# Attention and feed forward as one program, with the first eight products of batch 0 behind the last exponential

### Which function is being tuned?

```python
def attn(x, Wq, bq, Wk, bk, Wv, bv, Wo, bo):          # x: (16, 512, 256)
    q, k, v = (split_heads(x @ W + b) for W, b in ((Wq, bq), (Wk, bk), (Wv, bv)))
    rel = (pos[None, :] - pos[None, :].T)             # ALiBi bias
    scores = einsum('bhqd,bhkd->bhqk', q, k) / sqrt(16) + (slopes * rel)[None]
    ctx = einsum('bhqk,bhkd->bhqd', softmax(scores), v)
    return merge_heads(ctx) @ Wo + bo

def ffn(x, Wr, W1, b1, W2, b2):                       # W1[7]: (256, 1024), W2[7]: (1024, 256)
    gate = softmax(x @ Wr.T)[:, 7:8]
    return (gelu(x @ W1[7] + b1[7]) @ W2[7] + b2[7]) * gate

x = layernorm(x + attn(x, ...))
x = layernorm(x + ffn(x, ...))
```

### Which lines change?

`attention` and `feed_forward` become one function, `layers`, with one block and no barrier between. The feed forward's large tiles are laid over attention's (`over`), its PSUM tiles are attention's banks. Its weights are loaded in slot 14 and split on DVE in slot 15; the router's weights and the first batch's rows (`wr`, `yt`) are turned through `ps_side` in slot 15. Attention's slots end at 15. What lay in slots 16 to 18 is put at places between the first products of batches 0 and 1 (`ASIDE`, read by DVE at `READ_BEHIND`). The eight first products of batch 0 stand behind the last product of the probabilities and the values; they use four banks, and their router products follow them.

```diff
@@ the places of the pieces
-        ... (51, "proj", 2), (55, "nm", 0), (59, "proj", 3), (63, "cb", 1))
+        ... (51, "proj", 2), (55, "nm", 0), (59, "proj", 3), (63, "cb", 1),
+        (3, "wr", 0), (35, "yt", 0), (43, "yt", 1))
-FIRST, LAST = -1, BATCH + 2
+FIRST, LAST = -1, BATCH - 1
+ASIDE = {(-1, 1): ("wo", 0, BATCH), (-1, 3): ("wo", 1, BATCH), (-1, 5): ("ct", 0, BATCH), (-1, 6): ("ct", 1, BATCH),
+         (-1, 7): ("ct", 2, BATCH), (0, 0): ("ct", 3, BATCH), (0, 1): ("cb", 0, BATCH), (0, 2): ("cb", 1, BATCH),
+         (0, 4): ("wo", 0, BATCH + 1), (0, 5): ("wo", 1, BATCH + 1)}
+READ_BEHIND = {(-1, 1): (-1, 0), (-1, 3): (-1, 2), (-1, 5): (-1, 4), (-1, 6): (-1, 5), (-1, 7): (-1, 6)}
+SPLIT_WEIGHTS_AT = {26: 0, 28: 1, 37: 2, 41: 3}
@@ tiles
+        w1_raw = over("w1_raw", [P, CH, HIDDEN], "q_parts")
+        w1 = over("w1", [P, 2, CH, HIDDEN], "qs0", F32R)
...
+        ps_1 = [ps_max[0][:, i, :] for i in range(2)]
+        ps_2 = [ps_max[1][:, i, :].rearrange("p (a d) -> p a d", a=2) for i in range(2)]
+        ps_begin = ps_1 + [ps_max[1][:, i, :] for i in range(2)]
@@ SP: slot
+                if s == BATCH - 2:
+                    sync.dma_start(w1_raw[:], w1_view).then_inc(w1_in, 16)
+                    sync.dma_start(w2_raw[:], w2_view).then_inc(w2_in, 16)
...
+                if s == BATCH - 1:
+                    sync.wait_ge(y_saved, 16 * (s - 3))
+                    sync.wait_ge(xt_low, 2 * BATCH)
+                    sync.dma_start(y_turn[0][:], y_view[0]).then_inc(y_turn_in[0], 16)
+                    sync.dma_start(y_turn[1][:], y_view[1]).then_inc(y_turn_in[1], 16)
...
@@ PE
             slots(pe, slot)
+            probs_times_values(BATCH - 1, (BATCH - 1) % 2, 15)
+            def f_slot(s, e, has_n, has_f):
+                begin = isinstance(s, int) and s < 0
+                if has_n and not begin:
+                    turn_rows(s + 1, e, 0)
+                    turn_rows(s + 1, e, 1)
+                if has_f:
+                    second_product(s, e, 0)
+                    second_product(s, e, 1)
+                for i in range(HC):
+                    if has_n:
+                        first_product(s + 1, i)
+                        if i % 2 == 0 and not begin:
+                            router(s + 1, i // 2)
+                    if has_f:
+                        for half in SECOND_BEHIND[i]:
+                            second_product(s, e, half)
+                    for kind, j, at in asides(s, i):
+                        fill(kind, j, at)
+                if begin:
+                    for t in range(TILES):
+                        router(0, t)
@@ ACT: read
+                if kind == "yt":
+                    nc.scalar.activation(yt_hi[:, i], ps_side[:], ACT.Copy).then_inc(yt_high, 1)
@@ DVE: slot 15
+                    if s == LAST and u in SPLIT_WEIGHTS_AT:
+                        split_weight(SPLIT_WEIGHTS_AT[u])
@@ DVE: f_slot (the layer norms of batches 13 to 15)
+                if begin:
+                    normalise(0, BATCH - 3)
+                    normalise(1, BATCH - 3)
+                    dve.wait_ge(exp_full, BATCH * STEPS)
...
+                    for kind, j, at in reads_behind(s, i):
+                        read(kind, j, at, 0)
+                    if begin and i == 6:
+                        statistics(0, BATCH)
+                        statistics(1, BATCH)
...
@@ build
-    attention(nc, io, y1, q_parts, k_parts, rows)
-    feed_forward(nc, io, y1, out)
+    layers(nc, io, y1, out, q_parts, k_parts, rows)
```

More of the change, by code:

```diff
@@ L67, in uses_of @@
 def uses_of(s):
-    return [(u, kind, i) for u, kind, i in USES if within(s, *PRESENT[(kind, i) if kind == "nm" else kind])]
+    if s >= BATCH:
+        return [(0, kind, i) for kind, i, at in ASIDE.values() if at == s]
+    return [(u, kind, i) for u, kind, i in sorted(USES) if within(s, *PRESENT[(kind, i) if kind == "nm" else kind])]
 def used(s, kind, i):
@@ new lines, in layers @@
+        h_lo = [over("h_lo0", [P, HC, SEQ], "ks1", F32R), over("h_lo1", [P, HC, SEQ], "q_parts", F32R)]
+        act_out = over("act_out", [P, 4, SEQ], "vals0")
+        f_out = over("f_out", [P, 2, TILES, DIM], "vals1")
+        f_res, f_normed = f_out[:, 0], f_out[:, 1]
+        yt_hi, yt_lo = xt_hi, xt_lo
+        y_turn = [over("rows_to_turn0", [P, TILES, DIM], "xt"), sb("rows_to_turn1", [P, TILES, DIM])]
+        y_res = [sb(f"residual_rows{i}", [P, TILES, DIM]) for i in range(2)]
+        ffn = sb("ffn", [P, TILES, DIM])
@@ new lines, in layers @@
+        wr_raw = sb("wr_raw", [EXPERTS, DIM])
+        wr = sb("wr", [P, CH, 2, EXPERTS], F32R)
+        b1_raw = sb("b1_raw", [HC, P])
+        b1 = sb("b1", [P, HC])
+        b2 = sb("b2", [P, DIM])
+        top = sb("top", [P, TILES])
+        logits = sb("logits", [P, TILES, EXPERTS])
+        shifted = sb("shifted", [P, TILES, EXPERTS])
+        expd = sb("expd", [P, TILES, EXPERTS])
+        total = sb("total", [P, TILES])
+        f_inv = sb("f_inv", [P, TILES])
+        gate = [sb(f"gate{i}", [P, TILES]) for i in range(2)]
@@ new lines, in layers @@
+        b2_in = sem("b2_in")
+        w1_in = sem("w1_in")
+        yt_high = sem("yt_high")
+        w2_in = sem("w2_in")
+        wr_high = sem("wr_high")
+        w1_high = sem("w1_high")
+        w1_low = sem("w1_low")
+        w2_high = sem("w2_high")
+        w2_low = sem("w2_low")
+        y_turn_in = [sem(f"y_turn_in{i}") for i in range(2)]
+        y_res_in = [sem(f"y_res_in{i}") for i in range(2)]
+        t_full = sem("t_full")
+        t_high = sem("t_high")
+        t_read = sem("t_read")
@@ new lines, in layers @@
+        r_full = sem("r_full")
+        r_step = sem("r_step")
+        r_exp = sem("r_exp")
+        f1_full = sem("f1_full")
+        f1_act = sem("f1_act")
+        h_high = sem("h_high")
+        h_low = [sem(f"h_low{i}") for i in range(2)]
+        f2_full = sem("f2_full")
+        f2_read = sem("f2_read")
+        gated = sem("gated")
+        f_ln_stats = sem("f_ln_stats")
+        f_ln_moments = sem("f_ln_moments")
+        f_pool_through = sem("f_pool_through")
+        f_dve_through = sem("f_dve_through")
@@ L228, in slots, with f_slots, asides, reads_behind @@
                 slot(s, s % 2)
+        def f_slots(eng, f_slot):
+            f_slot(-1, 1, True, False)
+            f_slot(0, 0, True, True)
+            with eng.Fori(0, (BATCH - 2) // 2) as pair:
+                f_slot(Linear(pair, 2, 1), 1, True, True)
+                f_slot(Linear(pair, 2, 2), 0, True, True)
+            f_slot(BATCH - 1, 1, False, True)
+        def asides(s, i):
+            return [ASIDE[(s, i)]] if isinstance(s, int) and (s, i) in ASIDE else []
+        def reads_behind(s, i):
+            if not isinstance(s, int):
+                return []
+            return [use for at, use in ASIDE.items() if READ_BEHIND.get(at, at) == (s, i)]
         def has_a(s):
@@ L354, in _, with f_store @@
             slots(sync, slot)
-            sync.wait_ge(y_saved, BATCH * 16)
+            def f_slot(s, e, has_n, has_f):
+                if isinstance(s, int) and s < 0:
+                    return
+                if has_n:
+                    if not (isinstance(s, int) and s == 0):
+                        sync.wait_ge(gated, count(s * TILES))
+                        sync.dma_start(y_res[1 - e][:], y_view[count(s + 1)]).then_inc(y_res_in[1 - e], 16)
+                    sync.wait_ge(t_full, count(s * CH + CH))
+                    sync.dma_start(y_turn[1 - e][:], y_view[count(s + 3) % BATCH]).then_inc(y_turn_in[1 - e], 16)
+                if isinstance(s, int) and s == 0:
+                    keep(BATCH - 2)
+                    keep(BATCH - 1)
+                    sync.wait_ge(y_saved, BATCH * 16)
+                else:
+                    f_store(s - 1)
+            sync.wait_ge(side_full, used(BATCH - 1, "yt", 1))
+            sync.dma_start(y_turn[0][:], y_view[2]).then_inc(y_turn_in[0], 16)
+            sync.wait_ge(side_read, used(BATCH, "wo", 1))
+            sync.dma_start(x_res[:], x_view[BATCH - 1]).then_inc(xres_in, 16)
+            keep(BATCH - 3)
+            def f_store(w):
+                sync.wait_ge(f_ln_done, count(w + 1))
+                sync.dma_start(out_view[count(w)], f_normed[:]).then_inc(out_saved, 16)
+            f_slots(sync, f_slot)
+            f_store(BATCH - 1)
+            sync.wait_ge(out_saved, BATCH * 16)
         @block.tensor
@@ L449, in fill @@
                         last = nc.tensor.transpose(ps_side[:, g * P:(g + 1) * P], ctx_t[:, ((s - 1) * GROUPS + g) % KEPT, i * P:(i + 1) * P], ident[:])
+                if kind == "wr":
+                    pe.wait_ge(f_const_in, 16 * 2)
+                    for c in range(CH):
+                        nc.tensor.transpose(ps_side[:, c * EXPERTS:(c + 1) * EXPERTS], wr_raw[:, c * P:(c + 1) * P], ident[0:EXPERTS, 0:EXPERTS])
+                    last = nc.tensor.transpose(ps_side[:, CH * EXPERTS:CH * EXPERTS + HC], b1_raw[:], ident[0:HC, 0:HC])
```

(195 more changed lines are left out.)

395 lines of the change are left out of this document (75 added, 320 removed).

### What did one profiled run look like?

The page is one execution under the profiler, slowest core; times in us unless marked ns, Lnnn a source line. Parts: engine busy times, 40 slices in busy tenths (PEclk is TensorE's granted clock), DMA queues, the critical chain, the costliest instruction groups (busy, mean ns, idle before and its releaser), DMA issues. The chain is left out here.

```text
span 1425.5 us, 23483 instructions
## 1 busy us (share of the span) xinstructions
PE 1352.2 (95%) x8455; PEld 822.9 (58%) x8455; DVE 1070.8 (75%) x1681; ACT 834.8 (59%) x1492; POOL 169.2 (12%) x153
## 2 busy tenths in 40 slices
PE   4899999999999999999999999984799999999997
PEld 3434444444444444444444444323699999999997
DVE  5778888888988888888888888713556566565665
ACT  2277777777777777777777777760333333333331
POOL 0000000100000001001000010011322222222221
PEclk8699999999999999999999999975799999999999
DMA  6947447366374573773754645001411212112120
GB/s 189 151 96 121 113 122 121 108 150 120 105 150 94 131 135 101 139 127 99 149 117 114 130 96 99 18 15 62 151 46 52 81 44 88 44 55 77 44 88 30
DMA packets 102052, 141.54 MB, mean 99 GB/s; under 512 B 11544, under 2 KB 56104, under 8 KB 101928
## 3 DMA queue, kind: packets, MB, share of 16 engines
q1 hardware_dynamic: 101968, 140.44, 42.9%
HBM read 89.01 MB, written 50.46 MB: 98 GB/s over the span
## 5 line engine op out<-in xcount | busy, mean ns | idle before, releaser
L525 ACT ACTIVATE probs<-ps_exp 128x512 f32<-128x512 f32 x1024 | 562.4, 596 | 186.8 <-PE ps_exp L378 184.5
L640 DVE TENSOR_REDUCE mx<-ps_max 128x2 f32<-128x1024 f32 x512 | 615.6, 1217 | 57.7 <-PE ps_max L407 56.9
L378 PE MATMUL ps_exp<-qs,ks 52*128 52x512 f32 x1024 | 407.3, 465 | 14.3 <-ACT probs L525 12.9
L407 PE MATMUL ps_max<-ks,qs 50*128 50x512 f32 x1024 | 372.2, 458 | 12.2 <-DVE mx L640 7.3
L378 PEld LDWEIGHTS ps_exp<-qs,ks 52*128 52x128 f32 x1024 | 165.4, 185 | 315.0 <-ACT probs L525 274.7
L388 PE MATMUL ps_pv<-probs,vals 128*32 128x512 f32 x2048 | 276.0, 611 | 0.1
L1017 ACT ACTIVATE act_out<-ps,b 128x512 f32<-128x512 f32 x128 | 88.2, 689 | 183.0 <-PE ps L959 182.8
L407 PEld LDWEIGHTS ps_max<-ks,qs 50*128 50x128 f32 x1024 | 148.1, 189 | 21.5 <-DVE mx L640 13.9
L977 PE MATMUL ps<-w_hi,h_hi 128*128 128x256 f32 x512 | 148.1, 289 | 1.2 <-issue 1.1
L1097 DVE CAST h_hi<-act_out 128x512 fp32r<-128x512 f32 x128 | 57.1, 446 | 118.8 <-ACT act_out L1017 118.6
L977 PE MATMUL ps<-w_lo,h_hi 128*128 128x256 f32 x512 | 144.3, 282 | 0.0
(11 more groups left out here) (143 smaller groups left out, 1719.0 us busy)
## 6 DMA issues: line engine op xcount, KB each, us to landing
qs<-q_parts_dram SPq DMA_DIRECT2D x186, 128.0 KB, 5.9
ks<-k_parts_dram SPq DMA_DIRECT2D x186, 128.0 KB, 6.6
q_parts_dram<-q_parts SPq DMA_DIRECT2D x64, 256.0 KB, 2.1
k_parts_dram<-k_parts SPq DMA_DIRECT2D x64, 256.0 KB, 5.3
rows_to_turn<-attn_out SPq DMA_DIRECT2D x18, 512.0 KB, 4.7
xt<-in_inputs_turned SPq DMA_DIRECT2D x16, 512.0 KB, 3.8
x_res<-in_L_attn_inputs SPq DMA_DIRECT2D x16, 512.0 KB, 4.2
attn_out<-normed SPq DMA_DIRECT2D x16, 512.0 KB, 7.4
```

The lines of the kernel that those rows point to most:

```text
L378: nc.tensor.matmul(ps_exp[u % 2][:], ks[e][low:low + ROWS_EXP, c, kt * P:(kt + 1) * P], qs[e][low:low + ROWS_EXP, c, :], start=True, stop= ...
L407: last = nc.tensor.matmul(ps_max[n % 2][:, odd, :], qs[e][low:low + ROWS_MAX, c, qt * P:(qt + 1) * P], ks[e][low:low + ROWS_MAX, c, :], st ...
L525: nc.scalar.activation(probs[:, u % 8, :], ps_exp[u % 2][:], ACT.Exp).then_inc(exp_done, 1)
L640: nc.vector.tensor_reduce(mx[:, c // 4, qt, :].rearrange("p (o c) -> p o c", o=2)[:, :, c % 4:c % 4 + 1], ps_max[n % 2][:], AX_X, ALU.max) ...
```

### What were the times without the change?

| | before |
|---|---|
| time, median of 3 runs | 1427.71 us (1423.2 to 1427.73) |
| profiled execution, own time | 1427.32 us |
| its span | 1425.5 us |
| PE busy | 1352.2 us (95%) |
| DVE busy | 1070.8 us (75%) |
| ACT busy | 834.8 us (59%) |
| POOL busy | 169.2 us (12%) |

### What happened to the run time?

The edit saved 2.8% of the run time.

| | before | after |
|---|---|---|
| time, median | 1425.95 us (4 runs, 1423.2 to 1427.73) | 1384.88 us (4 runs, 1383.76 to 1387.1) |
| ratio, after to before | | 0.9716, 95% interval 0.9691 to 0.974 |
| profiled execution, own time | 1427.32 us | 1383.86 us |
| its span | 1425.5 us | 1382.1 us |
| PE busy | 1352.2 us (95%) | 1340.0 us (97%) |

A forecast was written before the change was run, and what follows sets the result against it. It took a serial stretch between the last product of probabilities and values and the first product as the bound: -49.7 + 4.0 + 5.6 + 2.0 + 2.5 = -35.6 us, so 1427.7 - 35.6 = 1392 us, range 1384 to 1403.

The forecast's parts named there:

- The gap to be closed: Between batch 15's last product of probabilities and values and batch 0's first product: first product starts 49.7 us earlier (1008.8 - 959.1).
- PE is full behind the first product: From batch 0's first product to the end PE has no gaps, so small pieces moved there add 4.0 and 5.6 us.
- The two groups of pieces: On PE among the first products: six turnings at 0.66 us add 4.0 us, four output halves at some 1.4 us add 5.6.
- Slot 15: Attention's last slot gains two turnings and two evictions by ACT in its exponential stream, priced at 2 us.
- Waits: First two feed-forward slots: waits on the single side bank and on DVE with a doubled list, put at 2.5 us.
- The clock: At the seam the first product begins at half clock before and after, so no difference beyond a few microseconds.
- The feared way to end slower: Interleaved pieces keep PE at half clock through two feed-forward slots, doubling about 50 us: 1440 us; chance of slower 0.01.

### Why was the prediction right?

The prediction was 1392 us within 1384 to 1403, and the kernel took 1384.88 us: the direction and the mechanism held, the time was 7.1 us lower than forecast, at the fast end of the range. Of the 7.1 us, 1.8 are the starting point: the forecast went from 1427.7 us, the median of three runs, and a fourth brought that to 1425.95 us. The gain was 41.1 us for the 35.6 forecast.

The main cause of the measured outcome: the first product of batch 0 begins 49.3 us earlier (959.44 for 1008.78 us), since nothing that stood in the serial stretch between the last product of probabilities and values and that first product stands there any more, and only 5.9 us come back behind it (422.7 for 416.7 us to the end). Three parts of that stretch, put back one behind the other, undo 31.4 of the 41 us; the last row is what is then left to the kernel before:

| what is put back (each with those above it) | median | step |
|---|---|---|
| nothing: the changed kernel | 1384.88 us | |
| the pieces of batches 14 and 15 in front of the first products | 1400.41 us | 15.5 us |
| W1 loaded and split behind the pieces | 1408.45 us | 8.0 us |
| the last rows stored before W1 is loaded | 1416.26 us | 7.8 us |
| the kernel before (barrier, other loads, slower pieces, longer load and split; no run of its own) | 1425.79 us | 9.5 us |

The order of the pieces is the largest single step. Of the last 9.5 us the two traces place 8.3 ahead of the first product: 3.4 in slower pieces, 2.0 in the barrier with the loads issued ahead of the weights, 2.9 in a longer load and split and the rows turned behind them. So drain and barrier come to about 9.8 us (7.8 + 2.0). The runs behind the middle rows scatter by 5 to 7 us, so each step is good to some 3 us.

Point by point, from the two profiled executions, which lie further apart than the medians (spans of 1425.5 and 1382.1 us, 43.4 us):

- The gap to be closed, predicted as 49.7 us: right (49.3 us; the 0.4 us short is the later end of slot 15).
- That PE is full behind the first product, so that every piece costs what PE needs for it: right. With the pieces left out the kernel took 1375.07 us, 9.8 us less. The two groups of pieces were priced at 4.0 us (six turnings) and 5.6 us (four output halves); the trace shows 2.7 and 5.6 us. The turnings were mis-sized because a row's duration of four transposes, 0.66 us, was taken for the time by which they hold up the stream, 0.45 us: the rows of the trace overlap (a turning of 0.60 us starts at 970.89 and the next matmul at 971.25), and the start of what follows tells the cost.
- Slot 15, priced at 2.0 us for two more turnings and evictions: mis-sized, 0.45 us in the trace. The rest found room in the exponential stream.
- Waits, priced at 2.5 us: 1.3 us, one wait, on DVE's layer norm of batch 15. With the pieces left out it is gone.
- The clock, expected to make no difference beyond a few microseconds: it gave about 1.4 us back. At the seam TensorE went from the last exponentials straight into first products, and the clock reached 2.4 GHz within the first two: eighteen matmuls took some 4.6 us, where before they took 6.0. That does not make the half clock the cause of the whole gain: with the pieces in front and extra matmuls that brought the clock to 2.4 GHz after the first four and held it there, the kernel still took 1396.6 us, 11.7 us more than with the pieces spread, of which some 1.9 are the first four extra matmuls.
- Not in the sum at all: the steady feed forward is a little faster after, 1.5 us over fourteen slots (from the second products of batch 2 to the end 347.3 us, 1034.8 to 1382.1, for 348.8, 1076.7 to 1425.5), for a reason that stays open, and the short wait ahead of the first second product fell from 1.1 to 0.6 us. The first is no accident of one execution: a slot, from one batch's second products to the next one's, takes 25.38 us before, and 25.24 to 25.26 us in each of the seven traces of the changed kernel and its variants (means of four to twelve slots).

The terms that were too dear (1.3 + 1.5 + 1.2) and those that were missing (1.4 + 1.5 + 0.6) make 7.5 us, nearly the 7.8 us between the 35.6 us forecast and the 43.4 us of these two executions. All of them erred on the same side, which is why the time came out near the edge of the range. The feared way to end slower, pieces that stall PE until it falls to half clock, is what happens with the pieces in front: PE was busy for 6 of 10 us there and the clock fell to half. Between first products of six matmuls it does not happen; the windows from 970 to 1020 us all read 1.00.

### What carries over to other kernels?

Where two stages meet, look for the chain of small steps through one bank: with the steps in front of the next stage, each behind the first cost 0.8 to 1.5 us of waiting beside its own work, and set between independent products that keep PE full they cost little more than their PE time (9.8 us in place of some 25, 1400.41 - 1375.07). A seam between stages is paid for in several coins: here the load and split of the weights 8.0 us, the drain of the last results 7.8 us, the barrier with the loads issued behind it about 2 us by the traces; putting one back cost its own share only (the weights, put back alone, 6.7 us). And the price of a short group of matmuls in a full stream is read from the start of what follows, not from its duration.

### What did the runs show of the hardware that was not expected?

One of the five executions of the kernel with the pieces put back in front and extra matmuls between them took 1412.27 us, 14.5 us more than the longest of the other four (1397.75), and it is the profiled one. The time was lost from 874 to about 915 us, in slot 14 and at the start of slot 15, far ahead of that edit. Of its timeline and its windows:

```profile
869.44 1.81 SPq L423 DMA_DIRECT2D qs<-m_parts  x3
...
876.59 0.49 PE L541 MATMUL ps_exp<-qs,ks 52*128 52x512 f32 x1 [2.30 <-DMA qs<-m_parts]
```

```profile
860.00:870.00 10.00, 10.00 (x69) 4.65 (x68) 8.95 (x11) 7.23 (x15) 0.00 (x0) 1.00 1.07 196
870.00:880.00 10.00, 7.70 (x48) 3.35 (x47) 6.65 (x9) 3.99 (x9) 1.67 (x1) 0.86 0.72 238
880.00:890.00 10.00, 9.74 (x38) 3.40 (x36) 5.65 (x8) 4.86 (x9) 0.69 (x1) 0.50 0.00 0
...
910.00:920.00 10.00, 9.32 (x51) 3.72 (x51) 7.41 (x11) 6.89 (x14) 0.50 (x1) 0.76 0.66 212
```

The row maxima, transfers of 8 KB, were issued from 869 to 871 us while the 2 MB of weights that the change loads in slot 14, issued at 861 us, were under way, and PE waited 2.3 us for them. Behind this one wait the granted clock fell to 0.50 and stayed there for over 30 us, although PE reads 9.74 busy of 10: 38 matmuls pass in ten microseconds instead of some 60. In this stretch PE sets the pace: from 880 to 910 us ACT waits 14.0 us for PE's scores, PE 0.8 us for ACT. A wait of 2.3 us thus went with a loss of about 14; why the clock stayed down with PE so busy is open.

On the queue, the Trainium skill ("DMA: Bandwidth & Descriptors", section "Queues, rings and completion order") says that on each DMA engine the descriptors of one issuer's ring are consumed in ring order. From that one would expect a small transfer to stand behind a large one of the same issuer, and this trace fits: PE could start only at 876.6 us, 5 to 8 us after the maxima were issued. It does not show that order is the reason, since busy transfer engines alone would delay them too.

That the early load has to do with it is likely and not proven. Transfers fill the engines from 860 to 870 us without it as well (DMA share 1.09 in the kernel before, 1.07 here), but with it they last longer: from 870 to 880 us the share is 0.29 before and 0.72 here. Of the four traces that load both weights in slot 14, three show a wait for the maxima (2.3 us here, 0.3 us with the pieces in front, 0.2 us with the pieces left out; the changed kernel's own shows none), and the four that do not load W1 there show none. The changed kernel's own four runs (1383.76 to 1387.1 us) show no such loss. Whether a later place that costs nothing at the seam would remove the risk was not tried.

The steady feed forward is slightly faster in the changed kernel. Twelve first-product matmuls in a row, by the chain of waits, before:

```profile
1057.53 2.81 PE ps L959 x12
```

and after:

```profile
1040.94 2.75 PE ps_max L724 x12
```

The shapes of these matmuls are the same and the clock reads 1.00 in both; one thing that differs is where the tiles lie in SBUF and PSUM. No run isolated this.
